# A routed adapter-FFN kernel on one core: load order, the passage between its two halves, and its result ring

**Profile.** The page is one execution under the profiler, slowest core; times in us unless marked ns, Lnnn a source line. Parts: engine busy times, 40 slices in busy tenths (PEclk is TensorE's granted clock), DMA queues, the critical chain, the costliest instruction groups (busy, mean ns, idle before and its releaser), DMA issues.

```text
span 802.2 us, 19441 instructions
## 1 busy us (share of the span) xinstructions
PE 733.3 (91%) x4273; PEld 618.4 (77%) x4274; DVE 492.3 (61%) x1864; ACT 346.0 (43%) x965; POOL 459.8 (57%) x395
## 2 busy tenths in 40 slices
PE   3899999999999999988769959999998999999694
PEld 3788887888888888865448848888887888888583
DVE  3676675676765767653769636666665666666361
ACT  2333332333322232321139636666655666665362
POOL 6333775656656656432606447676656575763564
PEclk9999999999999999998969999999999999999898
DMA  7574332442422323326615759798868897985686
GB/s 246 203 281 175 86 114 61 116 136 59 138 60 84 112 59 111 109 83 240 228 57 76 93 67 125 99 130 112 114 79 111 105 132 96 128 110 77 90 113 90
DMA packets 67492, 94.35 MB, mean 118 GB/s; under 512 B 30384, under 2 KB 33072, under 8 KB 65264
## 3 DMA queue, kind: packets, MB, share of 16 engines
q0 software_dynamic: 26112, 40.65, 36.9%
q1 hardware_dynamic: 39024, 46.44, 18.8%
q10 hardware_dynamic: 2304, 6.64, 2.2%
HBM read 39.63 MB, written 54.07 MB: 117 GB/s over the span
## 4 chain that ended last, share of the span: by engine, by line
PE 79%; DVE 7%; issue 5%; DMA 4%; ACT 3%; POOLq 1%; ACTq 0%; POOL 0%; DVEq 0%; SPq 0%
PE bank L593 76%; DMA out<-y_sb,tok_i 2%; PE bank L771 2%; PE bank L644 1%; DMA wrow<-in_cond_w,cond_row 1%; DVE z_lo L806 1%; DVE base_w_lo L806 1%; DVE z L979 1%; DVE sg L974 1%; ACT z_hi L503 1%; DVE x L962 0%; DVE wd_lo L806 0%; POOLq L420 0%; ACT yT L449 0%; ACT x1T L487 0%
## 5 line engine op out<-in xcount | busy, mean ns | idle before, releaser
L428 POOL DMA_INDIRECT out<-y_sb,tok_i x143 | 234.0, 1637 | 160.6 <-DMA out<-y_sb,tok_i 73.1
L368 POOL DMA_INDIRECT q_rows<-rows,slot_i x128 | 129.9, 1015 | 142.1 <-issue 123.3
L593 PEld LDWEIGHTS bank<-qxT,m_tile 128*128 128x128 f32 x1144 | 153.2, 197 | 40.3 <-issue 27.5
L593 PE MATMUL bank<-qxT,m_tile 128*128 128x128 f32 x1144 | 157.7, 282 | 21.8 <-issue 20.3
L585 ACT ACTIVATE y_sb<-bank,row_t 128x512 f32<-128x512 f32 x143 | 98.4, 688 | 126.5 <-PE bank L593 76.5
L593 PE MATMUL bank<-wd_hi,z_hi 128*128 x286 | 127.3, 445 | 0.0
L593 PE MATMUL bank<-wd_hi,z_lo 128*128 x286 | 115.0, 402 | 0.0
L593 PE MATMUL bank<-wd_lo,z_hi 128*128 x286 | 114.4, 400 | 0.0
L1109 DVE CAST tok_i<-row_t 128x1 uint32<-128x1 f32 x143 | 21.9, 153 | 111.9 <-ACT y_sb L585 111.9
L1072 DVE TENSOR_TENSOR z<-sg,bank 128x256 f32<-128x256 f32 x143 | 60.2, 421 | 42.1 <-ACT sg L551 40.8
L806 DVE TENSOR_TENSOR z_lo<-z,z_hi 128x256 fp32r<-128x256 f32 x175 | 74.7, 427 | 9.1 <-ACT z_hi L503 9.0
(11 more groups left out here) (157 smaller groups left out, 1381.6 us busy)
## 6 DMA issues: line engine op xcount, KB each, us to landing
stage<-in_gate_up SPq DMA_DIRECT2D x17, 1024.0 KB, 6.6
xt<-in_x SPq DMA_DIRECT2D x32, 256.0 KB
out<-x SPq DMA_DIRECT2D x32, 256.0 KB, 3.2
wd_raw<-in_down ACTq DMA_DIRECT2D x12, 512.0 KB, 7.9
q_rows<-pad_big SPq DMA_DIRECT2D x16, 330.0 KB, 4.7
row_t<-q_rows SPq DMA_DIRECT2D x143, 10.0 KB
out<-y_sb,tok_i POOLq DMA_INDIRECT x143
q_rows<-rows,slot_i POOLq DMA_INDIRECT x128, 2.3
```

Of the source, the lines that this page charges most:

```text
L368: pool.indirect_dma_start(out=q_rows, out_offset=bass.IndirectOffsetOnAxis(ap=slot_i[:, t % U, k:k + 1], axis=0), in_=rows[:, t % U, k, :] ...
L428: pool.indirect_dma_start(out=out, out_offset=bass.IndirectOffsetOnAxis(ap=tok_i[:, p % U:p % U + 1], axis=0), in_=y_sb[:, p % U, :], in_o ...
L593: return pe.matmul(o, lhsT, rhs, start=start, stop=stop)
```

**Timings so far.**

- median of three runs: 806.81 us
- the profiled execution: 803.94 us, of which the span is 802.2 us
- TensorE products: 733.3 us busy (91%)
- VectorE: 492.3 us (61%)
- GpSimd: 459.8 us (57%)
- ScalarE: 346.0 us (43%)
- indirect adds on GpSimd, 143: 234.0 us busy, 1637 ns each
- TensorE's share of the chain that ended last: 79%

**Reference program.**

```python
x = x + L0_ffn(einsum('bct,bcd->bdt', x, W[condition]))   # 32x32 mix per sequence; base 512x512 + LoRA, 2 of 8
h = L1_cond(x)                                            # rank-16 adapter of the sequence, one of 8
scores = sigmoid(h @ gate_w.T) + bias                     # 16 experts
topk_w, topk_idx = top_k(scores, 4); topk_w /= topk_w.sum()
out = sum_e cw[:, e] * ((silu(h @ Wg[e].T) * (h @ Wu[e].T)) @ Wd[e].T)   # inner width 256
out = out + (silu(h @ Sg.T) * (h @ Su.T)) @ Sd.T          # shared expert
return x + out
```

**Modification.**

- SyncE issues the second token tile, the four small inputs (before on ScalarE's queue) and all loads behind them when the first gather has landed; the adapter B load moves behind the first stage load.
- TensorE makes twelve 128x128 products of the identity with itself ahead of the first tile. Three of four base-weight chunks are split ahead of the first tile.
- The last four steps of the first half are written out by hand on each engine; the last six folds are cut in pieces between them, and the last fold lies in the lead of the loop. The late down-weight loads go from ScalarE's queue to SyncE's.
- The tables are worked out with tiles over 128 partitions, two columns, then turned by TensorE into three rows.
- `y_sb`, `tok_i` and the semaphores of the adds become rings of eight. At most four adds are in flight, by a wait on GpSimd.

The core of the diff:

```diff
+FLIGHT = 4
+WARM = 12
-        tile_e = sb("tile_e", [1, NS], I32)
-        tile_row = sb("tile_row", [1, NS], I32)
-        tile_new = sb("tile_new", [1, NS], I32)
+        tiles = sb("tiles", [3, NS], I32)
+        tile_e, tile_row, tile_new = (tiles[n:n + 1, :] for n in range(3))
-        y_sb = sb("y_sb", [P, U, D])
+        y_sb = sb("y_sb", [P, V, D])
...
             sp.dma_start(gl0_sb[:, :, :], gate_lora0).then_inc(s["gl0_in"], 16)
+
+            sp.wait_ge(w_in[0], 16)
             sp.dma_start(xt[:, 1, :], xr[P:2 * P, :]).then_inc(x_in[1], 16)
...
-            for k in range(sent, NE):
-                load_stage(k)
+            sp.wait_ge(s["base_mm"], NT)
+            for e in FREE_BASE:
+                load_down(e)
+            store(NT - 4)
+            load_stage(sent)
+
+            sp.wait_ge(s["x1_ready"], NT)
+            for e in FREE_X1:
+                load_down(e)
+            load_stage(sent + 1)
+            store(NT - 3)
+            load_stage(sent + 2)
+            store(NT - 2)
+            store(NT - 1)
...
-                for d in range(1, U):
+                for d in range(1, FLIGHT + 1):
                     v, w = back(u, p, d, V)
                     if late(u, p, V, d):
-                        pool.wait_ge(added[w % U], adds(v, w) + new)
+                        pool.wait_ge(added[w], adds(v) + (new if d < FLIGHT else 16))
...
-            turned_y(0)
-            for c in range(KC):
+            for c in range(KC - 1):
+                base_high(c)
+            turned_y(0)
+            base_high(KC - 1)
...
                     if late(v, w, V, U):
-                        act.wait_ge(added[w % U], adds(v, w))
-                    act.activation(y_sb[:, w % U, :], b_y[w % U][:, :], ACT.Copy, scale=row_t[:, w, W_COL:W_COL + 1])\
+                        act.wait_ge(added[w], adds(v))
+                    act.activation(y_sb[:, w, :], b_y[w % U][:, :], ACT.Copy, scale=row_t[:, w, W_COL:W_COL + 1])\
                         .then_inc(s["y_ready"], 1)
...
+            pe.wait_ge(s["consts"], 2)
+            for n in range(WARM):
+                mm(F[:, 0:P], ident[:, :], ident[:, :], True, True)
             turn_y(0)
...
+            f = LAST_FOLDS
+            turn_hw(NT - 1)
+            shared_gate_up(NT - 3)
+            lora(NT - 1)
+            turn_x1(NT - 2)
+            scores(NT - 3)
+            fold(f[0], [0])
+            adapter_in(NT - 2)
+            rank(NT - 4)
+            fold(f[0], [1])
+            turn_x1(NT - 1)
...
+            shared_down(NT - 2)
+            pe.wait_ge(s["tab_ready"], 2)
+            for n in range(2):
+                last = pe.transpose(HR[0:3, n * P:(n + 1) * P], tab[:, n, :], ident[:, :])
+            last.then_inc(s["tab_mm"], 1)
...
+                if isinstance(u, int) and -1 <= V * u + p <= 0:
+
+                    fold(f[5], [0, 1] if V * u + p < 0 else [2, 3])
...
             link(dve.tensor_tensor(
-                ge[:, :, :], iota_s[:, :].rearrange("p (s a) -> p s a", a=1).broadcast_to([1, NS, E1]),
-                tf[one, a, :].rearrange("p (a e) -> p a e", a=1).broadcast_to([1, NS, E1]), ALU.is_ge))
+                ge[:, :, :], iota_t[:, :].rearrange("p (s a) -> p s a", a=1).broadcast_to([P, 2, E1]),
+                tf[:, a, :].rearrange("p (a e) -> p a e", a=1).broadcast_to([P, 2, E1]), ALU.is_ge))
```

More of the change, by code:

```diff
@@ L81, in adaln_ffn_kernel @@
         z_lo = sb("z_lo", [P, 2, IC, P], F32R)
-        tok_i = sb("tok_i", [P, U], U32)
+        tok_i = sb("tok_i", [P, V], U32)
         tf = sb("tf", [P, 6, E1])
         ti = sb("ti", [P, 2, E1], I32)
-        iota_s = sb("iota_s", [1, NS])
-        with nc.sbuf_tensor("ge", [1, NS, E1], F32) as ge, nc.sbuf_tensor("ts", [1, 4, NS], F32) as ts:
-            pass
-        y_sb = sb("y_sb", [P, U, D])
+        iota_t = sb("iota_t", [P, 2])
+        ge = sb("ge", [P, 2, E1])
+        ts = sb("ts", [P, 4, 2])
+        tab = sb("tab", [P, 2, 3])
         m_tile = sb("m_tile", [P, 2, GU])
@@ L196, in ring @@
             return [sem(f"{name}{i}") for i in range(n)]
-        x_in, w_in, x1_out, scat, added = (ring(n, U) for n in ("x_in", "w_in", "x1_out", "scat", "added"))
+        x_in, w_in, x1_out, scat = (ring(n, U) for n in ("x_in", "w_in", "x1_out", "scat"))
+        added = ring("added", V)
         st_in = ring("st_in", 3)
@@ L219, in late, with adds @@
             return not isinstance(u, int) or n * u + p >= k
-        def adds(u, p):
-            return 16 * (V // U * u + p // U) + 16
+        def adds(u):
+            return 16 * u + 16
         def passes(eng, n, count, lag, lead, body):
@@ L249, in _ @@
             sp.dma_start(gl0_sb[:, :, :], gate_lora0).then_inc(s["gl0_in"], 16)
+            sp.wait_ge(w_in[0], 16)
             sp.dma_start(xt[:, 1, :], xr[P:2 * P, :]).then_inc(x_in[1], 16)
+            sp.dma_start(adapter_i[:, :], adapters).then_inc(s["small_in"], 16)
+            sp.dma_start(base_b_sb[:, :], base_b.rearrange("(a d) -> a d", a=1).broadcast_to([P, D]))\
+                .then_inc(s["small_in"], 16)
+            sp.dma_start(bias_sb[:, :], bias1.rearrange("(a d) -> a d", a=1).broadcast_to([P, E1]))\
+                .then_inc(s["small_in"], 16)
+            sp.dma_start(batch_i[:, :], batch_adapters.rearrange("(a d) -> a d", a=1).broadcast_to([P, BATCH]))\
+                .then_inc(s["small_in"], 16)
             sp.dma_start(lb0_sb[:, :], lora_b0).then_inc(s["lb0_in"], 16)
[L252 removed]
             sp.dma_start(aa_sb[:, :, :], adapter_a).then_inc(s["aa_in"], 16)
@@ L271, in _ @@
             sent = 3
-            for step in range(NT + 4):
+            for step in range(NT):
                 t = step + 3
@@ L293, in _ @@
                     store(step - 4)
-                done = sum(len(FOLD_AT.get(i, [])) for i in range(step))
+                done = sum(i in FOLD_AT for i in range(step))
                 while sent < min(done + 3, NE):
@@ L297, in _, with load_down @@
                     sent += 1
-            for k in range(sent, NE):
-                load_stage(k)
-            sp.wait_ge(s["tables"], 3)
+            def load_down(e):
+                sp.dma_start(wd_raw[:, IC * e:IC * e + IC, :], down[:, IC * e:IC * e + IC, :]).then_inc(wd_in[e], 16)
+            sp.wait_ge(s["base_mm"], NT)
[11 more added lines that the diff above has]
+            store(NT - 1)
+            sp.wait_ge(s["m_mm"], NE - 1)
+            for e in FREE_FOLD:
+                load_down(e)
+            sp.wait_ge(s["tables"], 1)
             sp.wait_ge(s["spare_out"], 16 * SPARE)
@@ L316, in _ @@
                 sp.wait_ge(x1_out[p], 16 * (NT // U))
-                sp.wait_ge(added[p], 16 * (-(-(NS - p) // U)) + 16)
+            for p in range(V):
+                sp.wait_ge(added[p], adds(-(-(NS - p) // V)))
         @block.gpsimd
@@ L387, in _ @@
             fill(iota_a[:, :, :], pattern=[[1, NA], [0, R]], base=0, channel_multiplier=0).then_inc(s["consts"], 1)
-            fill(iota_s[:, :], pattern=[[1, NS]], base=0, channel_multiplier=0).then_inc(s["consts"], 1)
+            fill(iota_t[:, :], pattern=[[P, 2]], base=0, channel_multiplier=1).then_inc(s["consts"], 1)
             pool.wait_ge(s["made"], 8)
@@ L403, in _ @@
                 if step == U:
[L404 to L407, removed]
+                    for n in range(V):
+                        pool.dma_start(out[TOK + n * PADS // V:TOK + (n + 1) * PADS // V, :],
+                                       zero_tile[0:PADS // V, :]).then_inc(added[n], 16)
                 t = step - 5
@@ L410, in _ @@
                     scatter(t)
-            pool.wait_ge(s["tables"], 3)
+            pool.wait_ge(s["tables"], 1)
             for p in range(U):
                 pool.wait_ge(x1_out[p], 16 * (NT // U))
-            pool.wait_ge(s["zeros_out"], 16)
+            for p in range(V):
+                pool.wait_ge(added[p], 16)
             def add_step(u, p):
@@ L458, in high, with base_high @@
                 act.copy(wd_hi[:, IC * e:IC * e + IC, :], wd_raw[:, IC * e:IC * e + IC, :]).then_inc(s["wd_hi"], 1)
-            def load_late(e):
-                act.dma_start(wd_raw[:, IC * e:IC * e + IC, :], down[:, IC * e:IC * e + IC, :])\
-                    .then_inc(wd_in[e], 16)
-            turned_y(0)
-            for c in range(KC):
+            def base_high(c):
                 act.wait_ge(base_w_in[c], 16)
                 act.copy(base_w_hi[:, c, :], stage[1][:, c, :]).then_inc(s["base_hi"], 1)
[L469 to L487, removed]
@@ new lines, in turned_hw, with turned_x1, shared_tanh @@
+            def turned_hw(t):
+                act.wait_ge(s["hwT_mm"], t + 1)
+                if t >= 1:
+                    act.wait_ge(s["r_mm"], t)
+                act.copy(hwT_hi[:, :], hwT_ps).then_inc(s["hwT_hi"], 1)
+            def turned_x1(t):
+                act.wait_ge(s["x1T_mm"], t + 1)
+                if t >= 1:
+                    act.wait_ge(s["q_mm"], t)
```

(270 more changed lines are left out.)

110 lines of the change are left out of this document (22 added, 88 removed).

**Predicted.** TensorE was taken to limit the loop, the gather and weight splits the start, TensorE's idle time, table wait and clock the passage. 4 + 12 + 17 = 33 us off 806.8 gave 774 us, between 757 and 791.

**Outcome.** Faster: a run takes 4.1% less time than it did.

The changed kernel takes 774.11 us, the median of four runs (773.36 to 776.13); the kernel before takes 806.39 us beside it. The ratio is 0.9592, with a 95% interval of 0.9558 to 0.9626: 32.3 us less. The profiled execution after has a span of 772.4 us, 29.8 us less than the span before, and it is this difference that the two traces can be asked for.

A forecast was written before the change was run, and what follows sets the result against it.

The forecast's parts named there:

- The start, forecast as a gain of 4 us: Before the first routing: 3.3 us from base-weight splits leaving the chain and about 1 from a faster gather, 4 us.
- The two terms of the step: At the start: 3.3 us for splits ahead of the first tile, about 1 us for fewer loads competing with the gather.
- the way to 815 us: Whole kernel: held-back loads cost the start 7.63 us, down weights delay folds, adds pace the loop; about 815 us, slower 0.06.
- The passage, forecast as 12 us: Between the halves: 12 us out of 7.9 idle, 6.5 waiting for the tables and about 3.6 of clock loss.
- The 6.5 us that TensorE stood before the loop: End of the passage: TensorE's wait for the tables, one of three sources from which 12 us were taken.
- The loop, forecast as 17 us: Eight places let ScalarE run ahead: 17 us of TensorE's 20.3 us of waits and roughly 15 of clock cost.
- GpSimd has the slack: In the loop: GpSimd's 73.1 us of waits for adds are what a longer ring hides.

**Why the prediction was right in its sum and wrong in two of its steps.**

The forecast was 774 us, from 4 us at the start, 12 in the passage between the two halves and 17 in the loop. The kernel takes 774.11 us. The main cause of the gain is the ring of eight result places instead of four. With the ring alone put into the kernel before, it took 785.74 us against 805.93; with only the reach of four places put back into the changed kernel, it took 795.40 us against 774.11. That is 20.2 and 21.3 us of the 32.3.

That the forecast was met to 0.1 us is luck. In the traces the stretches give -0.85 + 12.63 + 25.75 - 7.73 = 29.8 us against the forecast 33: 4.9 less at the start, 0.6 more in the passage, 1.0 more in the loop and behind it. The other 2.5 of the 32.3 us come almost wholly from the profiled execution of the kernel before, which at 803.94 us lay that much below its median of 806.39.

- **The start, forecast as a gain of 4 us: wrong, in its sign.** The first half came out 0.85 us later. The two terms of the step were there: the gather fell from 7.63 to 5.71 us, the weight splits left the chain, and the second tile's gate product began at 17.56 us instead of 23.83. What the step left out is that the loads which now wait for the gather include the third token tile. It was issued at 14.45 us instead of 8.60 and landed at 22.96 behind the other loads. TensorE waited 4.36 us for it and did the next products at half clock (0.63 us a product of 512 columns instead of 0.39). By the third tile all 6 us were gone. With SyncE's wait for the gather taken out, the kernel took 768.61 us. The prediction had named the held-back loads, but only as a part of the way to 815 us, and not as a term of its sum.
- **The passage, forecast as 12 us: 12.6 us in the traces (81.00 to 68.37), but not all from the sources named.** TensorE's idle time there fell by 8.3 us and its busy time by 4.4, with a clock of 0.95 instead of 0.90. The 6.5 us that TensorE stood before the loop, which the prediction counted as a wait for the tables and partly as gone, are still there as 6.3 us. The tables are ready 24 us earlier, but the first load of rows stands behind the last store and two weight loads in SyncE's queue. How much of the 12.6 us the hand-written order gives and how much the tables was not measured apart. The traces argue for the order: the last tile is ranked at 372 us instead of 391. The tables took 14.8 us behind it before and take 9.0 after, part of that a wait for TensorE. As an estimate from these figures, tables of 14.8 us would have ended at about 387 us, still ahead of the row load at 390.98.
- **The loop, forecast as 17 us: mis-sized, with a loss behind it that the sum did not have.** The mechanism was the one named: ScalarE stood for a place, and with it TensorE, at the changes of expert. The loop gained 25.75 us, since most of TensorE's idle time went (19.97 to 4.04 us) and its busy time fell by 9.8 us for the same products as the clock rose from 0.98 to 1.00. But that GpSimd has the slack, as the prediction said, holds over most of the loop and not at its end. The adds still go one at a time at a change of expert, 5.6 to 6.0 us apart near the end. The longer ring lets TensorE go ahead of them, so they finish later behind it. From the last product to the end it is now 19.65 us instead of 11.92. 25.75 - 7.73 = 18.0 us, close to the 17 by two errors that cancel.
- **The way to about 815 us did not come.** It would have needed the adds to set the pace of the whole loop. They set the end from about 695 us on; before that they held TensorE up once for long, for 2.75 us at 466.67 us.

The wait of one add for the one before is no mere caution of this kernel. The Trainium skill, "DMA: Bandwidth & Descriptors", section "Rules for kernel authors", says that an accumulating DMA reads its destination and writes it later, that another write in between is lost, and that one waits for the earlier DMA's semaphore. No run here shows such a loss; the trace shows the price of the wait: 4.5 to 6.5 us from issue to landing for one add on the chain.

**What to carry to other kernels.**

Where a producer on the critical engine feeds transfers that must at times go one by one, make the ring as long as the longest such series lasts in tiles. Here a series of four took 24.5 us, ten tiles of 2.42 us, and eight places still left one wait of 2.75 us; a ring longer than eight was not run. Then look at what is left behind the last product: a longer ring defers the wait, and the end pays a part of it back (here 7.7 of 25.8 us). Before a load is held back in favour of another, list all that stands behind it in the same queue and when each is first needed. A sum that comes out right says little about its terms; cut both traces at the same products and compare stretch by stretch.

**What the runs showed of the hardware that was not expected.**

At the very start the clock's column and the products can disagree. In the kernel before the column reads 1.00 from 10 to 20 us, but the first eight products of 128 columns took 2.05 us, against 1.05 us for the same eight later. In the changed kernel the column reads 0.50 from 12 to 14.5 us and again from 22 to 28 us, behind the wait of 4.36 us, and there it agrees with the products. So at the start the speed is read from the products. The idle products brought the first eight to 1.13 us where these began 1.86 us behind them; without the wait for the gather they began 3.60 us behind and took 2.05 us. The Trainium skill, "TensorE: Matmul & The Clock Gate", section "What's actually happening", calls the slow clock the default and says that activity releases it. The products' times agree with that (2.05 us at first, 1.13 close behind idle products); the column of the kernel before does not.

One short operation can be dear when it lies on one partition: the four steps over 2,288 entries took 2.5 us each in the tables before; spread over 128 partitions, 32 entries each, they take 0.18 or 0.19 us.
